# Gate products with both weight halves side by side, outputs in two halves, and the last pair's LoRA products moved

## The diff under test

Three things are changed. (1) The high and low halves of the gate weights stand side by side in one tile. A product with a high half of q or k on the left then takes 64 weight columns, both halves at once, and one with a low half 32; for each pair there are 32 products in place of 48. The low weights' sums come in columns of their own in G, and VectorE adds them in one more operation. (2) The two halves of the output wait each for its own two products of Y (counter y_p goes up by 2 for a pair); in the loop a signal instruction of VectorE stands ahead of each. The last pair's output is stored in two halves. (3) For the last pair, where body(16) has no pair t, all LoRA products of step 7 go ahead of the products for Y, and w2_p is signalled between them.

```diff
             dve.wait_ge(gat_p.sem, gat_p.at(p, 1))
-            stt(gb[:, :], G[:, 0:4 * NH], 1.0 / WS, bg[:, :], ALU.mult, ALU.add).then_inc(gat_s.sem, 1)
+            stt(gb[:, :], G[:, 4 * NH:8 * NH], 1.0 / WS, bg[:, :], ALU.mult, ALU.add).then_inc(gat_s.sem, 1)
             dve.wait_ge(gat_s.sem, gat_s.at(p, 1))
+            stt(gb[:, :], G[:, 0:4 * NH], 1.0 / WS, gb[:, :], ALU.mult, ALU.add).then_inc(gat_s.sem, 1)
+            dve.wait_ge(gat_s.sem, gat_s.at(p, 2))
             stt(gt[:, 0, :], gb[:, HB:], -1.0, gb[:, HB:], ALU.mult, ALU.min).then_inc(gat_s.sem, 1)
...
             for b in range(2):
-                o = G[:, 0:4 * NH].rearrange("p (k b h) -> p k b h", k=2, b=2)[:, :, b, :]
                 for c in range(2 * DC):
-                    for a, w in ((0, 0), (0, 1), (1, 0)):
+                    for a in range(2):
+                        n = (2 - a) * 2
                         l = qT[a][:, c, b, :] if c < DC else kT[a][:, c - DC, b * P:(b + 1) * P]
-                        last = mm(o, l, wgs[w][:, c, :].rearrange("p (k h) -> p k h", k=2),
-                                  start=(c == 0 and a == 0 and w == 0), stop=(c == 2 * DC - 1 and a == 1))
+                        o = G[:, 0:2 * n * NH].rearrange("p (k b h) -> p k b h", b=2, h=NH)[:, :, b, :]
+                        last = mm(o, l, wgs[:, c, 0:2 - a, :].rearrange("p w (k h) -> p (w k) h", k=2),
+                                  start=(c == 0 and a == 0), stop=(c == 2 * DC - 1 and a == 1))
             last.then_inc(gat_p.sem, 1)
...
-            dve.wait_ge(y_p.sem, y_p.at(u_, 1))
             if past(u_ - 1):
                 dve.wait_ge(st_o.sem, st_o.at(u_ - 1, 16))
             for b in range(2):
+                dve.wait_ge(y_p.sem, y_p.at(u_, b + 1))
+                apart(dve, u_, passed)
                 stt(xoo[:, 2 + b, :], Y[b][:, :], rtk[:, b:b + 1], xoo[:, b, :], ALU.mult, ALU.add)\
                     .then_inc(y_d.sem, 1)
...
             for b in range(2):
                 for a in range(2):
                     last = mm(Y[b][:, :], z2s[:, b, :], b2w[a][:, :], start=False, stop=(a == 1))
-            last.then_inc(y_p.sem, 1)
+                last.then_inc(y_p.sem, 1)
...
+            if isinstance(t, int) and u_ == NP - 1:
+                for b in range(2):
+                    sp.wait_ge(y_d.sem, y_d.at(u_, b + 1))
+                    sp.dma_start(o_d[u_][:, b, :], xoo[:, 2 + b, :]).then_inc(st_o.sem, 16)
-            if ok(u_):
+            elif ok(u_):
                 sp.wait_ge(y_d.sem, y_d.at(u_, 2))
                 sp.dma_start(o_d[u_], xoo[:, 2:4, :]).then_inc(st_o.sem, 16)
...
-            def piece(i, k, b):
-                for what in (1, 0):
+            def piece(i, k, b, parts=("u", "y")):
+                for what in (1, 0) if "u" in parts else (0,):
                     for a in range(2):
-                        last = lora2(i, k, b, what, a)
+                        last = lora2(i, k, b, what, a, parts)
                 return last
...
             if ok(u_):
                 pe.wait_ge(lo_d.sem, lo_d.at(u_, 2 * NS))
+            if ok(u_) and not ok(t):
+                for part in ("u", "y"):
+                    for k in range(2):
+                        for b in range(2):
+                            last = piece(NS - 1, k, b, part)
+                    if part == "u":
+                        last.then_inc(w2_p.sem, 1)
+            elif ok(u_):
                 piece(NS - 1, 0, 0)
```

More of the change, by code:

```diff
@@ L84, in flamingo_kernel @@
         b2w = [sb(f"b2w_{i}", [P, D], F16) for i in "hl"]
-        wgs = [sb(f"wg_{i}", [P, 2 * DC, 2 * NH], F16) for i in "hl"]
+        wgs = sb("wgs", [P, 2 * DC, 2, 2 * NH], F16)
         b1s = sb("b1s", [P, FC])
@@ L171, in flamingo_kernel @@
         qt_p, qt_h, qt_l = cnt("qt_p", 2), cnt("qt_h", 2), cnt("qt_l", 2)
-        gat_p, gat_s, gat_e, lf_d, lf_p = cnt("gat_p", 1), cnt("gat_s", 2), cnt("gat_e", 2), cnt("lf_d", 1), cnt("lf_p", 2)
+        gat_p, gat_s, gat_e, lf_d, lf_p = cnt("gat_p", 1), cnt("gat_s", 3), cnt("gat_e", 2), cnt("lf_d", 1), cnt("lf_p", 2)
         mx_d = cnt("mx_d", 4)
@@ L194, in flamingo_kernel @@
         w2_p = cnt("w2_p", NS)
-        z2_d, z2_p, z2_s, y_p, y_d = cnt("z2_d", 6), cnt("z2_p", 1), cnt("z2_s", 1), cnt("y_p", 1), cnt("y_d", 2)
+        z2_d, z2_p, z2_s, y_p, y_d = cnt("z2_d", 6), cnt("z2_p", 1), cnt("z2_s", 1), cnt("y_p", 2), cnt("y_d", 2)
         xo_d = cnt("xo_d", 3)
@@ L329, in _ @@
             steps(sp, body)
-            sp.wait_ge(st_o.sem, 16 * NP)
+            sp.wait_ge(st_o.sem, 16 * (NP + 1))
         @block.gpsimd
@@ L555, in body @@
                     if i == 6 and ok(p):
-                        act.wait_ge(gat_s.sem, gat_s.at(p, 2))
+                        act.wait_ge(gat_s.sem, gat_s.at(p, 3))
                         act.activation(gt[:, 1, :], gt[:, 0, :], ACT.Exp).then_inc(gat_e.sem, 1)
@@ L882, in body @@
                         dve.wait_ge(c_dve.sem, 1)
-                        ts(wgs[0][:, :, :], wg[:, 0:2 * DC, :], WS, None, ALU.mult).then_inc(c_dve.sem, 1)
+                        ts(wgs[:, :, 0, :], wg[:, 0:2 * DC, :], WS, None, ALU.mult).then_inc(c_dve.sem, 1)
                         dve.wait_ge(c_dve.sem, 2)
-                        stt(wgs[1][:, :, :], wg[:, 0:2 * DC, :], WS, wgs[0][:, :, :], ALU.mult, ALU.subtract)\
+                        stt(wgs[:, :, 1, :], wg[:, 0:2 * DC, :], WS, wgs[:, :, 0, :], ALU.mult, ALU.subtract)\
                             .then_inc(c_dve.sem, 1)
@@ L1040, in body @@
                             last.then_inc(z_p.sem, 1)
-                        if ok(u_):
+                        if ok(u_) and ok(t):
                             piece(NS - 1, 0, 1)
```

## The program it belongs to

```python
ig = concat(q, k, v) @ Wi + bi            # gates; q = layernorm(x), k = v = ctx
fg = concat(q, k, v) @ Wf + bf
D  = exp(log_D - max(log_D))              # log_D from cumsum(log_sigmoid(fg)) and ig, causal
C  = (q k^T / sqrt(dh)) * D
h  = (C / max(|sum C|, exp(-max))) @ v
x  = x + tanh(g_x) * head_norm(h) * ln_scale
n  = layernorm(x)
w_topk, idx = top_k(softmax(n @ W_r.T + b_r), 2)
for k in (0, 1):
    z1 = (n @ A1) * onehot(idx[k])
    h  = gelu(n @ W1.T + b1 + z1 @ B1 * 2)
    z2 = (h @ A2) * onehot(idx[k])
    y += w_topk[k] * (h @ W2.T + b2 + z2 @ B2 * 2)
out = x + tanh(g_f) * y
```

## Baseline

| what | before |
|---|---|
| median of 3 runs | 1179.05 us (1178.66 to 1179.16) |
| profiled execution: time, span | 1180.39 us, 1178.7 us |
| TensorE busy | 1084.4 us (92%) |
| VectorE busy | 1008.0 us (86%) |
| ScalarE busy | 816.7 us (69%) |
| GpSimd busy | 316.0 us (27%) |
| mean granted TensorE clock | 0.998 of full speed |
| output stores, 512 KB each | x16, 2.8 us to landing (median) |

### Its profile

How to read it: one execution, slowest core, us unless ns; L and a number is a source line. 1 busy time by engine, 2 the same in 40 slices (tenths; PEclk the granted TensorE clock), 3 DMA queues, 4 the chain that set the end, 5 groups by cost and what they waited for, 6 DMA issues and landing times.

```text
span 1178.7 us, 33034 instructions
## 1 busy us (share of the span) xinstructions
PE 1084.4 (92%) x12416; PEld 803.8 (68%) x12416; DVE 1008.0 (86%) x2034; ACT 816.7 (69%) x1802; POOL 316.0 (27%) x229
## 2 busy tenths in 40 slices
PE   1229999999999999999999999999999999999997
PEld 1226767777776777777777777777777777767764
DVE  5787989889898988989898898989899898988754
ACT  4658577777867777776877777686777768677442
POOL 1323232312323241232323133232313223231200
PEclk9999999999999999999999999999999999999999
DMA  6832040311203031210403031040313103020000
GB/s 237 302 89 92 20 145 20 108 53 61 82 18 143 18 121 39 80 63 18 143 18 125 36 105 39 17 142 18 125 36 107 53 13 129 0 91 20 1 19 18
DMA packets 42773, 87.41 MB, mean 74 GB/s; under 512 B 6256, under 2 KB 15088, under 8 KB 42096
## 3 DMA queue, kind: packets, MB, share of 16 engines
q1 hardware_dynamic: 42736, 86.91, 21.0%
HBM read 78.25 MB, written 8.65 MB: 74 GB/s over the span
## 4 chain that ended last, share of the span: by engine, by line
PE 71%; DVE 12%; ACT 9%; issue 5%; DMA 2%; SPq 0%; ACTq 0%; POOL 0%; DVEq 0%; POOLq 0%
PE hid L909 34%; PE y L909 21%; PE u_lora L909 5%; PE gates_av L909 4%; PE ring L909 4%; ACT hid L421 3%; DVE xoo L759 2%; ACT L421 2%; DVE hid L591 1%; DVE gv_l L602 1%; DMA xoo<-in_w2t 1%; ACT L505 1%; PE ring L1081 1%; DVE uc L811 1%; ACT gv_h L443 1%
## 5 line engine op out<-in xcount | busy, mean ns | idle before, releaser
L909 PE MATMUL hid<-xT_h,w_h 128*128 128x256 f16 x1024 | 280.3, 274 | 2.6 <-ACT hid L421 0.9
L909 PE MATMUL hid<-xT_h,w_l 128*128 128x256 f16 x1024 | 280.0, 273 | 0.0
L909 PE MATMUL hid<-xT_l,w_h 128*128 128x256 f16 x1024 | 279.9, 273 | 0.0
L421 ACT ACTIVATE hid<-hid,b1s 128x256 f32<-128x256 f32 x512 | 205.9, 475 | 63.2 <-DVE gv_l L605 38.0
L909 PE MATMUL y<-w_h,gv_h 128*128 128x512 f16 x512 | 194.4, 380 | 1.8 <-DVE xoo L759 1.0
L909 PE MATMUL y<-w_l,gv_h 128*128 128x512 f16 x512 | 194.0, 379 | 0.0
L463 ACT ACTIVATE decay<-decay,acol 128x128 f32<-128x128 f32 x512 | 154.3, 387 | 2.0 <-DMA decay<-mscr 1.8
L909 PE MATMUL y<-w_h,gv_l 128*128 128x512 f16 x512 | 149.2, 380 | 0.0
L909 PE MATMUL u_lora<-a,gv_h 128*128 128x128 f16 x1024 | 140.0, 219 | 6.6 <-ACT gv_h L443 5.7
L401 POOL TENSOR_TENSOR st<-st,mhalf 128x16 f32<-128x16 f32 x32 | 102.3, 3198 | 155.6 <-DVE st L650 155.6
L441 ACT ACTIVATE gv_h<-hid 128x512 f16<-128x512 f32 x128 | 80.3, 628 | 79.6 <-DVE hid L585 79.0
(11 more groups left out here) (181 smaller groups left out, 2399.3 us busy)
## 6 DMA issues: line engine op xcount, KB each, us to landing
decay<-mscr SPq DMA_DIRECT2D x64, 512.0 KB, 5.5
xin<-in_x SPq DMA_DIRECT2D x16, 512.0 KB, 3.4
kin<-in_ctx_T SPq DMA_DIRECT2D x16, 512.0 KB, 8.6
vin<-in_ctx_tok SPq DMA_DIRECT2D x16, 512.0 KB, 3.4
xres<-in_x SPq DMA_DIRECT2D x16, 512.0 KB, 7.9
out<-xoo SPq DMA_DIRECT2D x16, 512.0 KB, 2.8
hid<-in_w1t SPq DMA_DIRECT2D x2, 1024.0 KB, 9.8
xoo<-in_w2t SPq DMA_DIRECT2D x2, 1024.0 KB, 10.1
```

What stands on the lines that cost most here:

```text
L421: act.activation(hid[:, int(second), i % 2, k * T:(k + 1) * T], H[i % 2][:, k * T:(k + 1) * T], ACT.Gelu_apprx_tanh, bias=b1s[:, 2 * i + k ...
L909: return pe.matmul(out_, l, r, start=start, stop=stop, skip_group_check=True)
```

## Timing with the edit

The kernel needs nearly the same time, 0.39% more.

The kernel became slower: 1183.38 us against 1178.98 us, ratio 1.0039 (95% interval 1.0029 to 1.0049). The two profiled executions are a little closer together: 1183.35 against 1180.39 us, spans 1181.6 against 1178.7 us; the one before the change lies 1.4 us above its median. Repeats of the changed kernel lie between 1182.6 and 1185.19 us.

The account below looks back on a forecast made before the run. The prediction took the VectorE and GpSimd path to uc to bound the passes: 1179.05 + 2.8 (passes) + 0.8 (signals) - 3.45 (end) = 1179.2 us, stated as 1178.8 us for partly absorbed VectorE work; range 1173.0 to 1181.2 us.

Parts of the forecast that it names:

- the price of the passes: Loop passes: uc, the next high part and TensorE's next products come about 0.2 us later in 14 passes, +2.8 us.
- an added operation of 0.23 us: Behind the gates in each pass: VectorE takes one more operation, about 0.23 us more with its dependence.
- VectorE gapless: In a pass, up to the gates: VectorE has no idle gaps, like TensorE, which is hardly ever idle.
- an earlier TensorE only waits longer: Loop passes: at most 0.4 us less TensorE work per pass only lengthens its wait for uc, 4.4 us in 12 passes.
- strongest rival: Passes follow TensorE: 14 give back 0.3 us each, 4.2 us beside the end's 3.45: 1171.4 us; faster by over 0.2%: 0.37.
- The signal and wait between the output halves: In the loop: the added signal and wait cost 0.06 us in 13 passes, +0.8 us.
- The end: End of the last pair: LoRA order, first output half and smaller last store together gain 3.45 us.
- VectorE starts on the LoRA sums: Last pair: VectorE starts them 0.9 us after TensorE's first product instead of 3.48 us, a gain of about 2.5 us.
- the first output half waits for its own two products alone: Last pair: the first output half need not wait for the second half's two products, 0.45 us less.
- the smaller last store: End of the last pair: a smaller last store may give 0.5 us.
- The added work was thought to be absorbed in part: VectorE's added work: partial absorption was allowed for by saying 1178.8 us instead of the sum of 1179.2 us.

## Looking back

### Why the prediction was wrong

The main cause of the slower time: the change of the gates lengthens each pass by 0.45 us, 0.26 us by VectorE's added operation and 0.19 us by GpSimd. GpSimd's first small operation between VectorE's statistics and uc now meets VectorE's product for hid (a multiplication of 128x512 values in the feed-forward block) and takes 0.66 us in place of 0.22. Over 14 passes that is 6.3 us, against 3.6 us that the end of the last pair gains. With the gates put back and the rest as changed the kernel took 1175.53 us and a pass 68.20 us; with the whole change 1183.38 and 68.65 us. Passes and end make 2.7 of the 4.4 us lost; about 1.2 us more goes once, in the start-up, for a reason that stays open.

The step that failed is the price of the passes, +2.8 us where 6.3 us was measured: it went by VectorE's added operation alone, and took GpSimd's part and the effect of an earlier TensorE for unchanged. Step by step:

- The prediction let uc come about 0.2 us later a pass, for an added operation of 0.23 us. The operation was priced right: 0.26 us from its start to the next. But GpSimd's part between the statistics and uc was taken to be as long as before, 1.92 us, and it became 2.12 us. The prediction called VectorE gapless; it had one gap, of 0.28 us, between the statistics and the product for hid, and GpSimd's first operation needed it.
- The prediction held that an earlier TensorE only waits longer. TensorE did save 0.34 us a pass, and its wait for uc grew from 4.4 to 6.8 us in 12 passes. But it also did harm: with the 32 products and only one VectorE operation (the low weights' sums left out of the gates) the passes took 68.44 us, against 68.20 us with 48 products, and the kernel 1178.33 against 1175.53 us. With TensorE earlier, ScalarE's values are there earlier; VectorE then starts the product for hid without the gap in which GpSimd had done its first operation. The prediction's strongest rival, passes that follow TensorE and a time of 1171.4 us, falls by the same run.
- The signal and wait between the output halves were put at 0.06 us in 13 passes, with no row behind the figure. They cost nothing: with them and the old gates a pass had the same 68.20 us as before. These 0.8 us were too much, and hid a part of the error.
- The end was to gain 3.45 us, and the trace gives 3.6 us, by the three steps forecast: 2.5 us because VectorE starts on the LoRA sums 0.89 us after TensorE's first product (3.48 us before), 0.4 us because the first output half waits for its own two products alone, 0.7 us with the smaller last store. The prediction's 2.5, 0.45 and 0.5 us were close; for the last no row stood behind the figure.
- The added work was thought to be absorbed in part. Nothing of it was: from the sums of the gates to the statistics VectorE had no wait for another engine, so uc moved by the operation's full 0.26 us.

The loss is not a sum of two separate costs. With the second operation but TensorE as late as before, the kernel took 1184.00 us with passes of 68.77 us: each of the two, the later VectorE and the earlier TensorE, closes the gap of 0.28 us, and GpSimd is held up once, whichever does it. One run missed its forecast. With a wait that has VectorE start the product for hid behind GpSimd's first operation, that operation took 0.22 us again and uc came 0.12 us earlier behind the statistics, but the pass kept its 68.65 us and the kernel took 1183.15 us: a later operation of VectorE, the one for the low half of the attention's matrix, began 0.11 us later behind ScalarE, although ScalarE was on time. What holds it stays open.

### What to carry to other kernels

Work saved on the busiest engine was worth next to nothing here, because that engine already waited for another, and what was added on that other engine counted in full: compare the two at the wait that ends the stage, not by busy share. Before counting a chain through GpSimd as fixed, look at which VectorE operation lies beside it, and whether an idle gap keeps them apart; a faster producer can close that gap. A change in the tail is summed on its own: here it was a clean gain of 3.6 us that the loop ate up.

### What the runs showed of the hardware

An idle gap of VectorE was useful. GpSimd's operation on 128x2 float32 values took 0.22 us when no VectorE product lay beside it, and 0.66, 0.69 and 0.76 us when VectorE's product of two 128x512 float32 SBUF operands had started 0.10, 0.08 and 0.01 us ahead of it. In these three runs it ended 0.08 us after VectorE's operation each time, however late it had begun (1041.73 against 1041.65, 1037.82 against 1037.74, 1043.22 against 1043.14 us). So its end followed that of VectorE's operation; it was not slowed in proportion. The 0.08 us are less than the 0.22 us that it takes alone, so a part of it passed beside VectorE's operation. The other way round, VectorE's operation st on 128x16 values, with two inputs in SBUF and 0.18 us long before the change, took 1.02 us when GpSimd's conversion had started 0.19 us ahead of it, and ended 0.04 us after that.

The Trainium skill, page "SBUF — State Buffer", section "Who interferes with whom", says that a VectorE instruction with two SBUF inputs contends with a GpSimd instruction that reads SBUF; the trace agrees, with 0.66 to 0.76 us in place of 0.22. In its section "SBUF: two separate sides" it says that of two such instructions the one that starts first keeps the shared ports for its whole instruction while the other fully blocks; the ends 0.08 us behind VectorE's operation and 0.04 us behind GpSimd's agree with that, but for the part of GpSimd's 0.22 us that passed beside the other.
